# A recommender tower on one core: the steps of tiles 1 to 3 move from array tiles of 64x32 to array tiles of 64x128

## The chip, the cores and the metric

The kernel runs on one core of one Trainium2 chip. The metric is the device time of that core in microseconds. Before the change it is 838.2 us, the median of three runs (838.05 to 838.85). A profiled execution is told of by its span, which runs from the first to the last instruction; its own time is a little longer.

## The reference

For each of 2048 batch rows, 32 embedding rows of 64 numbers are looked up, one from each of 32 tables. Then:

```python
z     = sum(x, axis=-1)                                     # 32 numbers a batch row
outer = einsum('bpd,pde,bpe->bp', x[:, II], kernels, x[:, JJ])   # all 496 pairs i < j
h = concat([z, outer, dense_ctx])                           # 544 wide
h = relu(h @ W_top1 + b_top1)                               # 512
h = relu(h @ W_top2 + b_top2)                               # 256
y = h @ W_top3
```

Every pair of fields has its own 64x64 matrix, so nearly all the arithmetic is `x_i^T K_ij x_j` for 496 pairs. Everything is in float32.

## The kernel before

**Tiling.** The batch is cut into five tiles of 128, 384, 512, 512 and 512 rows (`WIDTHS`, line 11), worked through one after the other. Two fields side by side are a couple; a couple of a tile is gathered from the tables (POOL, line 384), transposed on TensorE by a matmul with the identity (line 611), and copied by ScalarE to `xt`, where a field's 64 numbers lie on 64 partitions and the batch rows along the free dimension.

**A step** (`do_step`, line 615) handles four pairs as two units. Unit 0 multiplies a field that lies on partitions 0 to 63 with the matrices of two target fields; unit 1 does the same for a field on partitions 64 to 127. The contraction has 64 rows, the result 128 columns (two targets of 64), written to `y[:, h, :]`, one PSUM bank for each unit. The function `step_columns` (line 81) says how many of the 128 columns one matmul takes: 128 in a tile that is under 256 wide (tile 0), 32 in the others. With 32 the loop on line 627 issues four column pieces for two units, eight matmuls a step; with 128 it issues two. A float32 matmul appears in the trace as two loads of weights and two MATMUL records, so these are 16 and 4 records a step. A tile has 124 steps.

VectorE multiplies a step's `y` with the target fields (line 576) into `prod`. The **sums** (`sum_group`, line 636) then add up the 64 products of each pair, as matmuls of a strip of ones against `prod`: contraction 64, 32 output columns, that is 64x32 array tiles in every batch tile, eight MATMUL records a step. Steps and sums go in groups of four steps (in tile 0, where four steps share one PSUM buffer, of 16). The **MLP** (`mlp1`, `mlp2`, `mlp3`) uses all 128 rows and 128 columns of the array, but for line 686, which takes 64 rows by 128 columns, and line 723, which has one column.

**Order.** The order of the work is written out by hand (`PLAN`, lines 186 to 205) and every engine walks through the same list. For a tile it is: a group of steps, then the sums of the group before, then the next group. The sums of a tile's last group stand after the first group of the next tile. Other work of TensorE stands ahead of given steps: transposes of couples (`visits`, `visits_ahead`), transposes of the field sums (step 76) and the MLP of the tile before (`mlp_steps`). A group begins at a step number that four divides. Where those numbers fall, in tiles 1, 2 and 3:

- ahead of the first step of a group (after the sums): tile 1 at steps 4, 8, 12, 44, 56, 72, 76, 100, 112 (9 groups); tile 2 at 4, 12, 20, 24, 28, 40, 56, 72, 76, 84, 100, 116 (12 groups); tile 3 at 4, 8, 12, 20, 28, 36, 56, 72, 76, 84, 100, 116 (12 groups)
- in the middle of a group: tile 1 at steps 14 and 26, tile 2 at step 2

A tile has 31 groups, so the other 60 of the 93 groups of tiles 1 to 3 begin straight after sums.

**Waits.** PSUM has three buffers `y` (`Y_SLOTS`), taken in the order of the plan; a step takes a buffer when VectorE has read it three uses earlier (`take_y`, line 590).

Of the kernel before, what the change touches and what calls it, by code (L numbers as in the profile page):

```python
# [4 lines left out]
P = 128  # L5
# [5 lines left out]
WIDTHS = [128, 384, 512, 512, 512]  # L11
TILES = len(WIDTHS)
# [4 lines left out]
Y_SLOTS = 3  # L17
GROUP_SLOTS = [4] * TILES
PROD_SLOTS = 8
SPLIT_WIDTH = 256  # L20
SETS = COUPLES // 4
QUADRANTS = 4
STRIPS = 32
# [56 lines left out]

def step_columns(t):

    return 32 if WIDTHS[t] >= SPLIT_WIDTH else P


def groups(t):
# [186 lines left out]
def tower_program(nc, dense, ids, tables, pair_k, w1, w1z, b1, w2, b2, w3, out):  # L273
# [4 lines left out]
    with ExitStack() as ctx:  # L278
# [310 lines left out]
        def _(pe):  # L589
# [25 lines left out]
            def do_step(t, d):  # L615
                units = units_of(STEPS[d])

                pe.wait_ge(act_read, copied(t, max(units[0][0], units[1][0]) // 2))
                if t == 0 and (d == 0 or k_chunk(d) != k_chunk(d - 1)):

                    pe.wait_ge(k_loaded[k_chunk(d)], 16)
                if d % pack(t) == 0:
                    take_y(y_use("step", t, d))
                y = y_part(t, d)
                w = WIDTHS[t]
                size = step_columns(t)
                for first in range(0, P, size):
                    columns = slice(first, first + size)
                    for h in range(2):
                        part = slice(DIM * h, DIM * h + DIM)  # L630
                        last = nc.tensor.matmul(y[columns, h, :], kw[part, d, columns],  # L631
                                                xt[part, slot_of(t, units[h][0] // 2), 0:w], start=True, stop=True)
                if d % pack(t) == pack(t) - 1:
                    last.then_inc(y_full, 1)
# [166 lines left out]
```

## Time and profile before

| | |
|---|---|
| time, median of three runs | 838.2 us (838.05 to 838.85) |
| profiled execution: its own time | 837.65 us |
| profiled execution: span | 835.9 us |
| TensorE busy (share of the span) | 809.3 us (97%) |
| VectorE busy | 620.5 us (74%) |
| ScalarE busy | 142.5 us (17%) |
| GpSimd busy | 484.1 us (58%) |
| instructions | 30329, of them 13964 matmul records on TensorE |

PE is TensorE's matmul records, PEld its weight loads, DVE VectorE, ACT ScalarE, POOL GpSimd. An operation is written as out<-in with the program's names; `64*32 64x512` on a matmul means 64 rows by 32 columns of the array, and 64 partitions by 512 elements of moving data. Matmuls are pipelined: the duration of one record includes its way through the array, and the next begins well before it ends, so what a matmul costs is read from the pieces of the chain of waits, which lie end to end, and not from the mean of its records.

### The profile page before, as it was taken

What the parts mean: (1) busy time and instruction counts of PE and PEld (TensorE: products, weight loads), DVE (VectorE), ACT (ScalarE), POOL (GpSimd) and SP (SyncE); (2) the same over time, 40 slices, a digit from 0 to 9 for tenths busy, and PEclk for the clock granted to TensorE, in tenths of its full rate; (3) what the DMA queues carried; (4) which work ended last, traced back from release to release, by engine and by line L of the source; (5) the groups of instructions that cost most, each with busy time, mean ns of one, the idle gap of its engine ahead of it and who ended that gap; (6) DMA issues with size and microseconds to landing.
All of it is one profiled execution on the core that took longest, in us unless ns stands there. A gap on an engine that the chain in (4) does not pass through costs nothing.

```text
span 835.9 us, 30329 instructions
## 1 busy us (share of the span) xinstructions
PE 809.3 (97%) x13964; PEld 347.5 (42%) x13964; DVE 620.5 (74%) x658; ACT 142.5 (17%) x219; POOL 484.1 (58%) x518
## 2 busy tenths in 40 slices
PE   2999999999999999999999999999999999999998
PEld 1777645554544333333333333333333333333333
DVE  1767488888864789888855588988855688988850
ACT  1213122020300320120210320020111212011002
POOL 6777777777777777777777677767743440000000
PEclk9999999999999999999999999999999999999999
DMA  8611111111111111111111111111100000000000
GB/s 325 215 31 32 28 30 30 30 31 30 30 28 27 28 29 29 31 29 29 27 28 28 24 27 29 29 26 29 29 17 14 15 20 2 2 2 2 2 2 0
DMA packets 24375, 29.24 MB, mean 35 GB/s; under 512 B 13365, under 2 KB 13623, under 8 KB 24122
## 3 DMA queue, kind: packets, MB, share of 16 engines
q0 software_dynamic: 16384, 16.81, 10.3%
q1 hardware_dynamic: 7856, 10.49, 3.7%
q8 instruction: 111, 1.82, 0.9%
q14 instruction: 14, 0.11, 0.0%
q10 hardware_dynamic: 10, 0.01, 0.0%
HBM read 27.27 MB, written 0.01 MB: 33 GB/s over the span
## 4 chain that ended last, share of the span: by engine, by line
PE 94%; DMA 2%; DVE 2%; issue 1%; POOL 1%; ACT 1%; DVEq 0%; ACTq 0%
PE y L631 51%; PE accs L649 26%; PE y L611 4%; PE y L693 4%; PE y L681 3%; PE y L710 3%; DMA rows<-tbl,ids_sb 2%; DVE prod L576 2%; PE y L686 1%; POOL rows L384 1%; PE y L723 1%; ACT xt L430 0%; PE y L662 0%; DMA ids_sb<-ids 0%; DVEq L278 0%
## 5 line engine op out<-in xcount | busy, mean ns | idle before, releaser
L576 DVE TENSOR_TENSOR prod<-y,xt 128x1024 f32<-128x1024 f32 (+3 forms) x570 | 579.6, 1079 | 166.4 <-PE y L631 165.8
L384 POOL DMA_INDIRECT rows<-tbl,ids_sb x512 | 483.4, 944 | 198.4 <-issue 119.3
L631 PE MATMUL y<-xt,kw 64*32 64x512 f32 (+2 forms) x8432 | 470.8, 549 | 4.8 <-DVE prod L576 2.3
L631 PEld LDWEIGHTS y<-xt,kw 64*32 64x32 f32 (+1 forms) x8432 | 174.7, 112 | 256.1 <-issue 221.2
L649 PE MATMUL accs<-prod,ones_strip 64*32 64x512 f32 (+2 forms) x4960 | 246.2, 505 | 1.7 <-issue 1.2
L649 PEld LDWEIGHTS accs<-prod,ones_strip 64*32 64x32 f32 x4960 | 97.8, 107 | 122.6 <-issue 104.0
L430 ACT COPY xt<-y 128x1024 f32<-128x1024 f32 (+2 forms) x48 | 34.9, 728 | 349.5 <-PE y L611 349.5
L548 DVE TENSOR_REDUCE z_rows<-rows 128x8 f32<-128x512 f32 (+2 forms) x80 | 43.0, 570 | 17.7 <-DMA rows<-tbl,ids_sb 17.7
L611 PE MATMUL y<-ident,rows 128*128 128x128 f32 x256 | 39.3, 286 | 17.0 <-DMA rows<-tbl,ids_sb 17.0
L611 PEld LDWEIGHTS y<-ident,rows 128*128 128x128 f32 x256 | 28.4, 142 | 42.0 <-issue 33.0
L461 ACT COPY h_in<-accs 128x1024 f32<-128x1024 f32 (+2 forms) x10 | 8.4, 842 | 139.7 <-PE accs L649 139.7
L693 PE MATMUL y<-h_in,w_sb 128*128 128x512 f32 (+2 forms) x80 | 30.2, 521 | 0.0
L681 PE MATMUL y<-h_in,w_sb 128*128 128x512 f32 (+2 forms) x80 | 30.0, 518 | 0.0
L710 PE MATMUL y<-h,w_sb 128*128 128x512 f32 (+2 forms) x80 | 28.8, 513 | 0.0
L485 ACT ACTIVATE h<-y,b_sb 128x512 f32<-128x512 f32 (+2 forms) x20 | 10.9, 598 | 79.3 <-PE y L693 79.3
L681 PEld LDWEIGHTS y<-h_in,w_sb 128*128 128x128 f32 x80 | 13.5, 190 | 16.5 <-issue 12.4
L710 PEld LDWEIGHTS y<-h,w_sb 128*128 128x128 f32 x80 | 13.8, 190 | 15.5 <-issue 13.6
L693 PEld LDWEIGHTS y<-h_in,w_sb 128*128 128x128 f32 x80 | 13.5, 190 | 16.1 <-issue 14.2
L449 ACT COPY xt<-xt 64x1024 f32<-64x1024 f32 (+2 forms) x20 | 17.5, 876 | 0.5
L447 ACT COPY xt<-xt 64x1024 f32<-64x1024 f32 (+2 forms) x20 | 17.4, 872 | 0.5
L497 ACT ACTIVATE h<-y,b_sb 128x512 f32<-128x512 f32 (+2 forms) x10 | 5.5, 598 | 59.4 <-PE y L710 59.4
L445 ACT COPY xt<-xt 64x512 f32<-64x512 f32 (+2 forms) x20 | 10.6, 531 | 17.8 <-DVE prod L576 17.5
(22 smaller groups left out, 67.0 us busy)
## 6 DMA issues: line engine op xcount, KB each, us to landing
rows<-tbl,ids_sb POOLq DMA_INDIRECT x512
kw<-pair_k SPq DMA_DIRECT2D x14, 512.0 KB, 9.7
w_sb<-w SPq DMA_DIRECT2D x1, 1024.0 KB
w_sb<-w SPq DMA_DIRECT2D x1, 512.0 KB
kw<-pair_k SPq DMA_DIRECT2D x1, 384.0 KB
kw<-pair_k SPq DMA_DIRECT2D x1, 256.0 KB, 3.8
w1z_sb<-w1z SPq DMA_DIRECT2D x1, 256.0 KB
ids_sb<-ids SPq DMA_DIRECT2D x1, 240.0 KB, 2.7
```

The lines of the kernel that those rows point to most:

```text
L384: pool.indirect_dma_start(out=rows[:, s, c, h, :], out_offset=None, in_=tables[f], in_offset=bass.IndirectOffsetOnAxis(ap=ids_sb[:, b, f:f ...
L430: nc.scalar.copy(xt[:, s:s + count, 0:w], y_banks[u % Y_SLOTS][:, 0:count, 0:w]).then_inc(act_read, 1)
L447: nc.scalar.copy(xt[DIM:P, x0:x3 + 1:3, 0:w], xt[DIM:P, d:d + 1, 0:w].to_broadcast([DIM, 2, w])).then_inc(extra_made, 1)
L449: nc.scalar.copy(xt[0:DIM, x1:x2 + 1, 0:w], xt[0:DIM, e:e + 1, 0:w].to_broadcast([DIM, 2, w])).then_inc(extra_made, 1)
L548: nc.vector.reduce_sum(z_rows[:, 0:rowsets(t), 0, 2 * k:2 * k + 2], rows[:, n % GATHER_SLOTS, 0:rowsets(t), :, :], axis=mybir.AxisListType ...
L576: nc.vector.tensor_tensor(prod_part(t, d, n), y_part(t, d, n), x, ALU.mult).then_inc(y_read, n)
L611: last = nc.tensor.transpose(y[:, h, P * c:P * c + P], rows[:, s, c, :, :].rearrange("p h d -> p (h d)"), ident[:])
L631: last = nc.tensor.matmul(y[columns, h, :], kw[part, d, columns], xt[part, slot_of(t, units[h][0] // 2), 0:w], start=True, stop=True)
L649: last = nc.tensor.matmul(accs[32 * q:32 * q + 32, n, 0:w], ones_strip[part, STRIPS - 1 - s:2 * STRIPS - 1 - s], prod_part(t, u // 2)[part ...
L681: nc.tensor.matmul(y[:, h, 0:w], w1_sb[:, c, n, j * P:(j + 1) * P], h_in[:, c, n, 0:w], start=c == 0 and n == 0, stop=False)
L693: last = nc.tensor.matmul(y[:, h, 0:w], w1_sb[:, CHUNKS - 1, n, j * P:(j + 1) * P], h_in[:, CHUNKS - 1, n, 0:w], start=False, stop=n == 1)
L710: last = nc.tensor.matmul(y[:, j, 0:w], w2_sb[:, c, j * P:(j + 1) * P], h1[:, c, 0:w], start=c == 0, stop=c == J1 - 1)
```

## The change

`step_columns` no longer asks for the tile's width, but for its number: every tile but the last (0 to 3) takes 128 columns at once, the last takes 32. Tile 0 had 128 already and tile 4 had 32, so tiles 1, 2 and 3 (384, 512 and 512 wide) change. There a step issues two matmuls of 64 rows by 128 columns in place of eight of 64 by 32. Their operands, results and buffers are the same, as are the sums, the plan, the waits and all other engines' instructions.

```diff
-SPLIT_WIDTH = 256
...
 def step_columns(t):
 
-    return 32 if WIDTHS[t] >= SPLIT_WIDTH else P
+    return 32 if t == TILES - 1 else P
```

## Rows read from the trace of the kernel before

**Rows 1.** The page: busy time, the granted clock, the shares of the chain.
```profile
PE 809.3 (97%) x13964; PEld 347.5 (42%) x13964; DVE 620.5 (74%) x658; ACT 142.5 (17%) x219; POOL 484.1 (58%) x518
...
PEclk9999999999999999999999999999999999999999
...
PE y L631 51%; PE accs L649 26%; PE y L611 4%; PE y L693 4%; PE y L681 3%; PE y L710 3%; DMA rows<-tbl,ids_sb 2%; DVE prod L576 2%; PE y L686 1%; POOL rows L384 1%; PE y L723 1%; ACT xt L430 0%; PE y L662 0%; DMA ids_sb<-ids 0%; DVEq L278 0%
```
**Rows 2.** Stretches of L631's instructions alone, one row a tile (1 to 4).
```profile
81.34:225.25 143.91, 93.01 (x1984) 38.29 (x1992) 1.00 0.15 30
225.25:416.65 191.40, 114.51 (x1984) 35.40 (x1984) 1.00 0.15 29
416.65:612.84 196.19, 113.66 (x1985) 34.34 (x1985) 1.00 0.15 28
612.84:803.30 190.46, 112.86 (x1984) 34.37 (x1976) 1.00 0.04 8
```
**Rows 3.** Tiles 1 to 3, every engine: stretch, length; busy of PE, PEld, DVE, ACT, POOL.
```profile
81.34:612.80 531.46, 529.86 (x9388) 219.25 (x9380) 424.86 (x425) 93.03 (x129) 393.65 (x418) 1.00 0.15 29
```
**Rows 4.** Chain of waits, 380 to 440 us (tile 2 into 3): start, length, work.
```profile
389.81 3.43 PE y L631 x64
393.25 1.72 PE accs L649 x32
394.96 3.43 PE y L631 x64
...
405.26 1.02 PE y L611 x8
406.29 3.59 PE y L631 x64
409.88 1.72 PE accs L649 x32
...
422.04 3.63 PE y L681 x8
425.67 1.06 PE y L686 x4
```
**Rows 5.** VectorE in order of time, 384 to 407 us: start, length, [idle before].
```profile
395.93 4.62 DVE L576 TENSOR_TENSOR prod<-y,xt 128x1024 f32<-128x1024 f32 x4 [0.53 <-PE y L631]
405.62 1.27 DVE L548 TENSOR_REDUCE z_rows<-rows 128x8 f32<-128x512 f32 x2
```
**Rows 6.** Chain of waits after the last step, 800 to 836 us.
```profile
816.00 3.43 PE y L681 x8
819.43 1.06 PE y L686 x4
820.49 3.63 PE y L693 x8
824.12 6.88 PE y L710 x16
```
**Rows 7.** PE in order of time around 425.6 us, single records.
```profile
425.08 0.59 PE L681 MATMUL y<-h_in,w_sb 128*128 128x512 f32 x1
425.60 0.70 PE L686 MATMUL y<-z_in,w1z_sb 64*128 64x512 f32 x2
```
**Rows 8.** PE in order of time around 64.01 us (tile 0), single records.
```profile
63.77 0.31 PE L631 MATMUL y<-xt,kw 64*128 64x128 f32 x2
64.00 0.31 PE L649 MATMUL accs<-prod,ones_strip 64*32 64x128 f32 x3
```
**Rows 9.** Chain of waits in tile 0, 41 to 68 us.
```profile
51.03 1.12 PE y L631 x16
...
59.08 1.99 PE y L631 x32
```
**Rows 10.** Groups of instructions by form (mean ns of one).
```profile
L631 PE MATMUL y<-xt,kw 64*32 64x512 f32 x5952 | 341.2, 591 | 0.0
```
**Rows 11.** PE in order of time around 405.21 us, single records.
```profile
404.63 0.64 PE L649 MATMUL accs<-prod,ones_strip 64*32 64x512 f32 x8
405.20 0.33 PE L611 MATMUL y<-ident,rows 128*128 128x128 f32 x1
```

## The prediction

> **What bounds the kernel now.** I read the page first. TensorE is busy 97% of the span, the chain that ended last lies on it almost wholly (steps on L631 51%, sums on L649 26%), and the granted clock is full in all 40 slices, the higher of its two levels, 2.4 GHz [rows 1]. The reader is to see that no other engine has a comparable share: VectorE has 74%.
>
> Then I asked which stretch the change touches. Tiles 1 to 4 show some 1984 step records each, and tiles 1 to 3 run from 81.3 to 612.8 us [rows 2]. In that stretch TensorE is busy 529.9 of 531.5 us [rows 3]. So whatever lengthens TensorE's work there lengthens the kernel, and a loss has no idle time to hide in.
>
> Third, the chain inside that stretch, because it lies end to end and shows what a group of four steps costs. In the plain rhythm it is 3.43 us for the 64 records of four steps and 1.72 us for the 32 of their sums, 5.15 us together [rows 4]. Eight records run side by side, so this is 8 and 4 rounds of 0.429 us. A single matmul on the whole array, in a run of its own kind, takes the same: eight in 3.43 us, again 0.429 [rows 6]. The small array tiles therefore waste nothing: a round of eight costs what one full matmul costs. And between steps and sums, both 64x32, the chain shows no loss at all.
>
> Fourth, what it costs where the form changes. The steps after eight transposes take 3.59 instead of 3.43 us: 0.16 us to enter the 64x32 form. Line 686 (64x128, two rounds) takes 1.06 us where two rounds of 0.429 are 0.86: 0.20 us to enter the 64x128 form [rows 4, 6].
>
> Last, VectorE, which is next after TensorE: four steps cost it 4.62 us, and before each such group it waits 0.53 us for a step [rows 5]. It follows TensorE, not the other way round.
>
> **The change part by part.** *Rounds.* A step of tiles 1 to 3 has now 16 records in two rounds of eight; it will have 4 in two rounds of two, one for each half of the rows. The same array is filled for the same number of columns of moving data, so I take 0.429 us for a round as before. A 64x128 round at 512 wide stands in the trace only in line 686, too short for a rhythm. Tile 0 has the rhythm at 128 wide: 16 records more cost 1.99 - 1.12 = 0.87 us, 0.109 a round [rows 9], against 0.429/4 = 0.107. So a round of the new form loses between nothing and that difference of 0.002 us, which over 3 x 124 x 2 = 744 rounds is 0 to 1.5 us. I take 0, because the weight load, if it is what costs the 0.002, has four times as long to hide at 512. The 12 records and 12 loads that each step loses save nothing, since the round is not set by their issue: one record or eight, it is 0.429.
>
> *From steps to sums.* The sums stay at 64x32, so every group of tiles 1 to 3 now leaves the 64x128 form for them: 3 x 31 = 93 changes of form where there were none. (The sums of tile 3's last group lie behind tile 4's first group, those of tile 0's behind tile 1's, so the count is 93.) The price of entering 64x32 from another form is 0.16 us, by the steps after transposes [rows 4]. Is there a price between two forms with the same 64 rows? Tile 0 has just this change: the last pair of step records starts at 63.77 and the first sum at 64.00, 0.23 us where a round there is 0.109 [rows 8, 9], so 0.12 before the first sum has even begun. Lower bound 0.09, the wait alone at another change of form (from 425.08 to 425.60 is 0.52 against 0.429 [rows 7]); upper bound 0.25, the dearest entry I find (below). I take 0.16: 93 x 0.16 = 14.9 us.
>
> The Trainium skill, TensorEngine Tiling (Array Packing), section Key Properties, says that a change of the tiling mode, not one of the tile alone, drains the engine. Tile 0's gap agrees with it; the page gives no figure for the drain, so the sum doesn't use it.
>
> *From sums to steps.* Sixty groups begin straight after sums (93 less the 9 + 12 + 12 with other work ahead). Each of them now enters 64x128. Price 0.20 us by line 686 at the same width; lower bound 0.16, the other entry; upper 0.25, tile 0's 1.12 us for 16 records that cost 0.87 in the run [rows 9]. I take 0.20, as the nearest in width: 60 x 0.20 = 12.0 us.
>
> *From transposes or the MLP to steps.* 33 groups begin after such work, and 3 are cut in the middle by it. They enter 64x32 today for 0.16 and 64x128 afterwards for 0.20: 36 x 0.04 = 1.4 us, with 0 and 36 x (0.25 - 0.16) = 3.2 as bounds. Leaving sums or steps for that work costs the same in both kernels: the other form is entered with its drain either way.
>
> *Other engines.* VectorE gets a step's result at the same rhythm and is never asked for more: a group is to last 5.15 + 0.36 = 5.51 us, VectorE needs 4.62, so its wait grows from 0.53 to about 0.9. In a group with eight transposes TensorE spends 1.02 + 3.59 + 1.72 = 6.33 us, VectorE 4.62 + 1.27 = 5.89 [rows 4, 5]. No wait is added in the program, and nothing is queued anew. Gathers are paced by steps done, and come later with them. Tiles 0 and 4 and the tail keep their time.
>
> Sum: 14.9 + 12.0 + 1.4 = 28.3 us, on the profiled execution's 837.65 us: 865.95. The median of the runs shown is 0.55 above that execution, so 866.5 us, 3.4% slower. Bounds: 93 x 0.09 + 60 x 0.16 = 18.0 below, 93 x 0.25 + 60 x 0.25 + 3.2 + 1.5 = 43.0 above, so 856 to 881.
>
> **The rivals.** *Weight loads in the open.* With only two tiles in the array, both are busy in every round, and a load of 128 columns could have to wait until its half of the rows is idle. Price: the first pair of line 686, whose load nothing covers, lasts 0.70 us [rows 7], an ordinary 512-wide step record 0.59 [rows 10]: 0.11 a round, 744 x 0.11 = 82 us more, so 948. Against it: 16 full matmuls with loads of 128 columns and all rows busy take 6.88 us [rows 6], 0.43 each, and tile 0's rounds of two take 0.109 in all, too little for a load of 0.11 beside the work. Chance 3%.
>
> The Trainium skill, TensorE: Matmul & The Clock Gate, section The mechanism (Part 3), says that a load overlaps running matmuls only if it goes to other rows of the array, or to the background buffer of weights. Its first half alone would make this rival true; the 6.88 us above speak for the second.
>
> *Eight tiles cost more than two.* The last eight records of a sum start one after another and span 0.64 us together [rows 11], a single one lasts 0.59: a stagger of 0.05 a round, about 0.01 for two tiles. If the stagger were part of each round, the new rounds would be 0.04 shorter: 744 x 0.04 = 29.8 us back, 838.2 + 28.3 - 29.8 = 836.7, not slower. It decides where a new round is under about 0.39 us. Against it: rounds of eight already follow each other at 0.429, like single matmuls, so the staggers overlap. Chance 3%.
>
> *Cheap change of form.* Only one direction drains, or the entry into the sums hides its small load: the lower bounds without the 33 mixed groups, or 14.9 us alone, so about 850 to 857. Tile 0's two directions both cost something, but at a quarter of the width. Chance 7%.
>
> *Knock-on.* The drains set PSUM buffers or products late and TensorE begins to wait for VectorE at the head of groups: 0.2 us a group more, 93 x 0.2 = 19, so 885. VectorE's growing slack speaks against it. Chance 4%.
>
> **How the numbers follow.** The forecast has 83%, with 858 to 876 as its own range: the bounds, drawn in where several prices would all have to lie at one end. I give the same range for 8 in 10; the rivals hold the remaining 17%. A measurement of this kernel tells 0.2% (1.7 us) from no change. Slower gets 0.97; the stagger rival is split between no change (0.02) and faster (0.01).
>
> **What would show it.** In the changed kernel's chain, a plain group of tiles 2 and 3 should read about 3.64 us for steps (16 records) and 1.88 for sums (32), in place of 3.43 and 1.72; a group after transposes about 3.63 and 1.88; tile 4 unchanged at 3.43 and 1.72. VectorE should wait about 0.9 us before a group. The stretch of tiles 1 to 3 should grow from 531 to about 560 us. It is wrong if steps grow by 0.8 us a group (loads in the open), if they shrink below 3.43, or if the sums stay at 1.72.

## The result, and the profile after

The changed kernel takes 863.97 us (median of eight runs, 863.17 to 864.35), the kernel before in the same runs 838.30 us (838.01 to 838.85). The ratio is 1.0303, 95% interval 1.0292 to 1.0314: 25.7 us slower, where 28.3 was forecast. The profiled execution's span went from 835.9 to 862.9 us.

The page after, the lines that answer to [rows 1]:

```profile
PE 836.1 (97%) x9500; PEld 354.3 (41%) x9500; DVE 620.4 (72%) x658; ACT 142.5 (17%) x219; POOL 484.0 (56%) x518
...
PEclk9999999999999999999999999999999999999999
...
PE y L630 52%; PE accs L648 27%; PE y L610 4%; PE y L692 3%; PE y L680 3%; PE y L709 3%; DVE prod L575 1%; PE y L685 1%; PE y L722 1%; POOL rows L383 1%; DMA rows<-tbl,ids_sb 1%; PE y L661 0%; DMA ids_sb<-ids 0%; ACT xt L429 0%; DVEq L277 0%
```

(One line of the file is gone, so steps are L630, sums L648, transposes L610.) A third of TensorE's records went, and it is busy 27 us longer, at the same clock. A reader who looks at the count of instructions alone would expect the opposite. The stretches of the steps' records, one row a tile, answer to [rows 2]:

```profile
83.28:235.25 151.97, 93.31 (x496) 43.31 (x497) 1.00 0.15 28
235.25:435.08 199.83, 115.09 (x497) 44.40 (x497) 1.00 0.14 28
435.08:639.95 204.87, 114.82 (x497) 44.69 (x504) 1.00 0.12 23
639.95:830.01 190.06, 112.46 (x1983) 34.12 (x1976) 1.00 0.04 8
```

The first number after each stretch is its length. Tiles 1, 2 and 3 grew by 8.1, 8.4 and 8.7 us, 25.2 together; tile 4 did not. Tile 1 begins 1.9 us later: that falls into tile 0, whose code is the same and which waits for loads and gathers. With it the two profiled spans lie 27.0 apart, the medians 25.7; the 25.2 are nearly all of the latter.

The chain of waits after, in tile 2, answers to [rows 4]:

```profile
400.03 1.02 PE y L610 x8
401.06 3.63 PE y L630 x16
404.69 1.88 PE accs L648 x32
406.57 3.63 PE y L630 x16
```

and in tile 4, which has 64x32 everywhere:

```profile
709.57 3.43 PE y L630 x64
713.00 1.72 PE accs L648 x32
714.72 1.02 PE y L610 x8
715.74 3.60 PE y L630 x64
```

Read them against each other: a plain group of four steps is 3.63 instead of 3.43, its sums are 1.88 instead of 1.72. A group after transposes was dear before too (3.60 in tile 4), and is hardly dearer now.

Where the 0.16 and the 0.20 lie is seen in single records at the two borders, from steps to sums and back:

```profile
404.09 0.60 PE L630 MATMUL y<-xt,kw 64*128 64x512 f32 x2
404.62 0.61 PE L648 MATMUL accs<-prod,ones_strip 64*32 64x512 f32 x1
...
405.07 0.64 PE L648 MATMUL accs<-prod,ones_strip 64*32 64x512 f32 x8
...
405.93 0.64 PE L648 MATMUL accs<-prod,ones_strip 64*32 64x512 f32 x8
406.50 0.69 PE L630 MATMUL y<-xt,kw 64*128 64x512 f32 x1
...
407.03 0.60 PE L630 MATMUL y<-xt,kw 64*128 64x512 f32 x2
```

Three pieces make the price. First a wait: in a run of one form a round starts 0.43 us after the one ahead of it. Here the first record of the new form starts 0.52 after the last record of the old one, both at 404.62 and at 406.50 (the last of the pair starts at 404.10, the last of the eight sums at 405.93 + 0.64 - 0.59 = 405.98). That is 0.09 at each border. Second, the first round of the new form is longer: the next one starts after 0.45 us in the sums and after 0.53 in the steps, 0.02 and 0.10 more than 0.43. I read that as the first weight load, of 32 and of 128 columns, which no matmul covers. Third, the eight records of a round start one after another over 0.05 us, a pair within 0.01; at a border the new form waits for the last of them. So sums pay 0.09 + 0.02 + 0.05 = 0.16 and steps 0.09 + 0.10 + 0.01 = 0.20.

VectorE after, in answer to [rows 5]:

```profile
390.11 4.62 DVE L575 TENSOR_TENSOR prod<-y,xt 128x1024 f32<-128x1024 f32 x4 [0.89 <-PE y L630]
```

The same work, with a wait of 0.89 us ahead of it instead of 0.53: the 0.36 of the two borders is handed on to VectorE as idle time.

### The profile page after: what moved, and what is told of

It reads as the page before. It is cut to its first block, busy times and chain, and to the rows that moved or that the text cites. A ratio compares the mean times of both kernels' runs of the same rounds, so it can differ in the third digit from the quotient of the medians.

```text
span 862.9 us, 21401 instructions
## 1 busy us (share of the span) xinstructions
PE 836.1 (97%) x9500; PEld 354.3 (41%) x9500; DVE 620.4 (72%) x658; ACT 142.5 (17%) x219; POOL 484.0 (56%) x518
## 4 chain that ended last, share of the span: by engine, by line
PE 95%; DVE 1%; issue 1%; DMA 1%; POOL 1%; ACT 0%; DVEq 0%; ACTq 0%
PE y L630 52%; PE accs L648 27%; PE y L610 4%; PE y L692 3%; PE y L680 3%; PE y L709 3%; DVE prod L575 1%; PE y L685 1%; PE y L722 1%; POOL rows L383 1%; DMA rows<-tbl,ids_sb 1%; PE y L661 0%; DMA ids_sb<-ids 0%; ACT xt L429 0%; DVEq L277 0%
## 5 line engine op out<-in xcount | busy, mean ns | idle before, releaser
L630 PE MATMUL y<-xt,kw 64*32 64x512 f32 (+3 forms) x3968 | 474.1, 546 | 4.8 <-DVE prod L575 2.5
L630 PEld LDWEIGHTS y<-xt,kw 64*128 64x128 f32 (+1 forms) x3968 | 199.9, 148 | 250.9 <-issue 218.4
L648 PE MATMUL accs<-prod,ones_strip 64*32 64x512 f32 (+2 forms) x4960 | 246.4, 508 | 3.2 <-issue 2.7
L648 PEld LDWEIGHTS accs<-prod,ones_strip 64*32 64x32 f32 x4960 | 79.4, 106 | 149.5 <-issue 88.3
L610 PE MATMUL y<-ident,rows 128*128 128x128 f32 x256 | 39.2, 286 | 15.9 <-DMA rows<-tbl,ids_sb 15.8
L610 PEld LDWEIGHTS y<-ident,rows 128*128 128x128 f32 x256 | 28.5, 142 | 40.4 <-issue 34.1
```

Source lines behind the costliest of these rows:

```text
L610: last = nc.tensor.transpose(y[:, h, P * c:P * c + P], rows[:, s, c, :, :].rearrange("p h d -> p (h d)"), ident[:])
L648: last = nc.tensor.matmul(accs[32 * q:32 * q + 32, n, 0:w], ones_strip[part, STRIPS - 1 - s:2 * STRIPS - 1 - s], prod_part(t, u // 2)[part ...
```

## The experiments

The theory (A): each change of the array's form costs 0.16 to 0.20 us, and nothing else changed. The rivals: (B) a round of 64x128 is itself slower at these widths, a cost by the step; (C) TensorE's order of waits on VectorE changed.

**Sums in the steps' form.** If the border is the cause, one form on both sides must take the loss away, with the steps still at 64x128.

```diff
-        ones_strip = sb("ones_strip", [P, 63])
+        ones_strip = sb("ones_strip", [P, STRIPS - 1 + P])
...
-                for u in range(2 * first, 2 * end):
+                size = STRIPS if t == TILES - 1 else P
+                for u in range(2 * first, 2 * end, size // STRIPS):
...
-                        last = nc.tensor.matmul(accs[32 * q:32 * q + 32, n, 0:w],
+                        last = nc.tensor.matmul(accs[32 * q:32 * q + size, n, 0:w],
-                                                ones_strip[part, STRIPS - 1 - s:2 * STRIPS - 1 - s],
+                                                ones_strip[part, STRIPS - 1 - s:STRIPS - 1 - s + size],
```

> The changed kernel with the sums of tiles 0 to 3 in 64x128 array tiles too: one matmul of 128 columns for every fourth unit, so that the sums of three quarters of the pairs are left out, in as many rounds as before (4 a group). Steps and sums then have one form. Theory A (the 0.16 and 0.20 us at each change of form are the whole loss): pieces of the chain back at 3.43 and 1.72 us in tiles 1 to 3; what stays is 36 entries from transposes or MLP at 0.04 more, and about 2 us fall away in tile 0, so 835 to 840 us. Theory B (a round of 64x128 is itself slower at 384 and 512 wide, by about 0.07 us a step): 864 us as the changed kernel, or more. Theory C (stretches of TensorE are reordered by waits on VectorE): between, and VectorE's wait before a group unchanged at 0.9 us.

Measured: 836.89 us against 838.84 for the kernel before, ratio 0.9982 (0.9973 to 0.9992). Its chain in tile 2:

```profile
404.26 1.02 PE y L610 x8
405.28 3.63 PE y L630 x16
408.91 1.72 PE accs L649 x8
410.63 3.43 PE y L630 x16
```

Steps of 64x128 take 3.43 us when the sums ahead of them have their form, and 3.63 behind transposes, which don't. The sums are back at 1.72. Theory B is out: the wide tiles are no slower. The 3.63 behind transposes is also the only price of the 64x128 form that is left, entry from other work. VectorE's wait is back too, at the 0.53 us of the kernel before and not at 0.9, so theory C is out as well:

```profile
411.54 4.62 DVE L575 TENSOR_TENSOR prod<-y,xt 128x1024 f32<-128x1024 f32 x4 [0.53 <-PE y L630]
```

**Twice as many borders**, and the same groups in 64x32 as a control.

```diff
-GROUP_SLOTS = [4] * TILES
+GROUP_SLOTS = [4, 2, 2, 2, 4]
```

In the changed kernel:

> The changed kernel with groups of two steps in tiles 1 to 3, so twice as many changes of form: 186 from steps to sums, 150 from sums straight to steps. Theory A: 93 x 0.16 + 90 x 0.20 = 32.9 us more than the changed kernel, 897 us; pieces of 1.92 us for two steps and 1.02 for their sums. Theory B (cost by the step): 864 us.

In the kernel before:

> The kernel before with groups of two steps in tiles 1 to 3: the control for the run with as many groups in 64x128. Theory A: steps and sums have one form, so a border costs nothing: 838 us, within 2 us. If shorter groups cost something by themselves (waits on products, on sums), it shows here, and counts against reading the other run as changes of form.

Measured: 893.47 us with 64x128 steps, 832.69 us with 64x32; against 838.84 for the kernel before, ratios 1.0662 (1.0644 to 1.068) and 0.9933 (0.9917 to 0.995). The chain of the first:

```profile
422.27 1.92 PE y L630 x8
424.19 1.02 PE accs L648 x16
```

and of the second, at about the same time:

```profile
407.45 1.72 PE y L631 x32
409.17 0.86 PE accs L649 x16
```

Again 0.20 and 0.16, now for every two steps. Only the pair may be compared, since the control did not stay at 838: 893.47 - 832.69 = 60.8 us. By the prices of the prediction, 186 entries into the sums, 150 straight into the steps and 36 from other work are 186 x 0.16 + 150 x 0.20 + 36 x 0.04 = 61.2. The control was a miss: it gained 6 us where I expected nothing.

**Half the columns.**

```diff
-    return 32 if t == TILES - 1 else P
+    return [P, 64, 64, 64, 32][t]
```

> The changed kernel with the steps of tiles 1 to 3 in 64x64 array tiles, four matmuls a step (tile 0 stays at 64x128). Theory A: every border still changes the form. Into the sums 0.16 us as before, into the steps 0.16 to 0.18 (half the weight load of 128 columns in the open): steps' pieces about 3.60 us, sums' 1.88, 93 x 0.16 + 60 x 0.17 less 2.6 us by which the changed kernel came out under its sum = 22.5, so 861 us. If the drain came only with full 128-column tiles: 838 us. If the loss grew with the columns of a tile and not with the change: about half way, 850 us.

Measured: 860.06 us, ratio 1.0263 (1.0246 to 1.028). The chain:

```profile
408.47 3.59 PE y L630 x32
412.06 1.88 PE accs L648 x32
```

A change between 64x64 and 64x32 costs 0.16 us each way, so the second and third case, 838 and 850 us, are out: the price does not ask for full 128-column tiles, and does not halve with the columns. The steps' price is 0.04 us less than at 128 columns, and single records show where:

```profile
413.87 0.64 PE L630 MATMUL y<-xt,kw 64*64 64x512 f32 x1
...
414.35 0.61 PE L630 MATMUL y<-xt,kw 64*64 64x512 f32 x4
```

The first round of steps is 0.48 us long, 0.05 over 0.43, where it was 0.10 over with 128 columns and 0.02 with 32: this piece goes with the columns of the first weight load.

**Where the control's 6 us come from.** In tile 1 the chain of the kernel before reads:

```profile
182.76 2.72 PE y L631 x64
185.48 1.29 PE accs L649 x32
...
190.78 1.94 PE y L631 x48
192.72 0.08 issue
192.80 0.88 PE y L631 x16
```

A step is two rounds, and 32 sums are four rounds in 1.29 us, 0.322 each. Eight rounds of steps would be 2.58; they take 2.72, and at times 1.94 + 0.08 + 0.88 = 2.90, where the fourth step comes late. In the first of these groups, VectorE's first step and the weight loads of TensorE's fourth are

```profile
183.50 0.96 DVE L576 TENSOR_TENSOR prod<-y,xt 128x768 f32<-128x768 f32 x1 [0.46 <-PE y L631]
...
184.57 0.21 PEld L631 LDWEIGHTS y<-xt,kw 64*32 64x32 f32 x16 [0.57 <-issue]
```

The fourth step takes the `y` buffer of the first, since there are three. VectorE has read that buffer at 183.50 + 0.96 = 184.46, and the loads start 0.11 later. VectorE takes 0.96 us for a step here, TensorE 0.64, so TensorE runs ahead within a group and is caught at its fourth step. With groups of two in tile 1 alone, the edit `[4, 2, 4, 4, 4]`:

> The kernel before with groups of two in tile 1 alone. If the gain of the shorter groups is the wait of 0.14 us for a y buffer at the fourth step, which tile 1's chain shows in each of its 31 groups (2.72 us for four steps where eight rounds of 0.322 are 2.58): 31 x 0.14 = 4.3 us less, 834 us. If it is spread over all tiles: 836 us.

Measured: 833.34 us against 838.31, ratio 0.9944 (0.9931 to 0.9958), 5.0 us. Its chain in tile 1 has two steps in four rounds without such a loss:

```profile
182.82 1.29 PE y L631 x32
```

So most of the control's 6 us come with tile 1: 5.0 by the medians, and in the profiled execution 3.8 of the 4.3 us by which its span is shorter lie in tile 1's stretch. Not all of that is the fourth step: the kernel before also waits once for a gather in tile 1 (shown further down), and the run with groups of two does not. In tiles 2 and 3 a late fourth step happens now and then. One place in the kernel before, again VectorE's first step and the loads of TensorE's fourth:

```profile
412.71 1.22 DVE L576 TENSOR_TENSOR prod<-y,xt 128x1024 f32<-128x1024 f32 x1 [0.68 <-PE y L631]
...
414.05 0.21 PEld L631 LDWEIGHTS y<-xt,kw 64*32 64x32 f32 x16 [0.79 <-issue]
```

The first step of this group begins on TensorE at 411.39; VectorE has read it at 412.71 + 1.22 = 413.93, and the loads of the fourth step start 0.12 later. Its first round was due at 411.39 + 6 x 0.429 = 413.96. The view calls the wait issue, since no releaser was paired; the buffer's release is what the times fit. Why VectorE began this group 0.15 us later than its neighbours is open.

Groups of two in tile 4 as well, `[4, 2, 2, 2, 2]`:

> The kernel before with groups of two steps in tiles 1 to 4. Theory A1 (the 6 us that groups of two in tiles 1 to 3 gained are TensorE's wait for a y buffer at the fourth step of a group, about 0.14 us a group in tile 1, where a step is shorter on TensorE than on VectorE and three buffers run out): tile 4 is 512 wide, where the wait shows in few groups, so it adds little, but the tail has a last group of half the size: 1 to 2 us, so about 831 us. Theory A2 (the gain is a gather or an accident of tile 1): 832.7, the same as with tiles 1 to 3 alone.

Measured: 832.91 us against 838.04, ratio 0.9942 (0.9929 to 0.9956): no more than without tile 4, so A1's 1 to 2 us from the tail were a miss. A smaller last group moves sums from the tail into the tile and takes none away. The number by itself is that of A2; the buffer wait rests on the rows above and on the run with tile 1 alone.

**64x32 in tile 0 too.** The change's opposite, from the kernel before:

```diff
-    return 32 if WIDTHS[t] >= SPLIT_WIDTH else P
+    return 32
```

> The kernel before with tile 0's steps in 64x32 array tiles too, so that no tile changes the form between steps and sums. Theory A: 7 entries into the sums (0.16) and 3 straight into the steps (0.20) fall away in tile 0, about 1.7 us, part of it under waits for gathers: 836.5 to 838.3 us. If at 128 wide eight matmuls a round are bound by their issue: slower, 839 to 842 us.

Measured: 864.74 us against 838.04, ratio 1.0331 (1.031 to 1.0352). The second case named the direction, but a loss of 1 to 4 us, and it is 26.7. VectorE's first multiply of tile 1 comes at 110.4 us instead of 82.3. Who waited for whom between 20 and 110 us (us in total, times, longest):

```profile
PE y L631 <- issue: 15.7, 14, 2.4
PE accs L649 <- issue: 8.5, 7, 1.8
```

TensorE stands still 24 us in 21 pieces, waiting for no engine. In that stretch the DMA view counts 22 packets of the queue that brings instructions, against 11 in tile 0 of the kernel before, and all 21 pauses begin 0.2 to 1.9 us after the start of such a packet. I read it as TensorE eating its instructions faster than they come, where a record moves only 128 columns; that it is the loading of code was not tried by itself. A small part may be the clock: the granted clock of these 90 us is 0.96 on the mean of its two levels, 1.2 and 2.4 GHz, where tile 0 of the kernel before has 1.00. By that TensorE lost at most about 0.04 x 90 = 3.6 us.

**A price for stops.** If entering a form costs 0.16 us, then doing the MLP and the transposes of field sums at steps where couples are transposed anyway should gain. The edit, in the kernel before:

```diff
-    return (4, 4, 8, 12) if t == 1 else (4, 12, 20, 28)
+    return {1: (4, 4, 14, 26), 2: (12, 24, 40, 56)}.get(t, (8, 20, 36, 56))
...
-    work[76].append(("fields", t, 0))
+    work[{1: 100, 2: 84, 3: 84}.get(t, 76)].append(("fields", t, 0))
```

> The kernel before with the MLP and the transposes of the field sums moved to steps at which couples are transposed anyway: 14 separate stops for 128x128 work less in tiles 1 to 4 (3, 4, 4, 3). All work is done, in another order. Theory A: a stop costs one entry into 128x128 (about 0.16) and one back into 64x32 (0.16): 14 x 0.32 = 4.5 us less, 834 us. Rival: the neighbours of the merged work wait for its buffers and nothing is gained: 838 us or more.

Measured: 834.67 us against 838.04, ratio 0.9967 (0.9955 to 0.9979), 3.4 us of the 4.5. In the profiled executions tiles 1 to 4 gained 3.8 us, and 0.65 was lost ahead of tile 1, where the order of work is the same. Late groups go on in it: one behind sums, at 445.23, takes 3.62. But they cost no more than before (1.5 us in tiles 2 to 4, 1.4 in the kernel before), so what is left of the 4.5 is open.

**Together.** All three edits:

> The three together: 64x32 everywhere, groups of two in tiles 1 to 4, merged stops. If they add up: 838.5 - 1 - 7.5 - 4.5 = 825.5 us; at least 828 if the merged stops meet the shorter groups' waits.

Measured: 856.93 us, ratio 1.0226 (1.0212 to 1.024), a miss, with tile 0's loss in it. Without that one:

> The kernel before with the two edits that gained, tile 0 left as it was: groups of two in tiles 1 to 3 and merged stops. If they add up: 838 - 5.5 - 3.4 = 829 us. If the merged stops took away the same waits as the shorter groups: 832 us.

Measured: 829.44 us against 838.31, ratio 0.9895 (0.988 to 0.991): 8.9 us, the two gains add up. This kernel beats both, with all steps of the wide tiles in 64x32.

## Why the prediction was right

*The reading of the bound* held: TensorE had no idle time to hide the loss in, and what it lost the kernel lost.

*Rounds.* Taken at no difference; with one form on both sides four steps of 64x128 take the same 3.43 us. Right, and so the rivals of loads in the open (82 us) and of the stagger (30 us back) are both out: a round of two costs what a round of eight does. The open load and the stagger do exist, but once at a border and not in every round.

*From steps to sums, 0.16.* Measured 1.88 - 1.72 = 0.16. *From sums to steps, 0.20.* Measured 3.63 - 3.43 = 0.20. *From other work, 0.04 more.* Measured 3.63 - 3.59 = 0.04 at 512 wide; in tile 1 it is 2.91 after against 2.90 before. All three prices were taken from entries between other forms in the trace before, and at 512 wide they hold to the hundredth that the views show. That is more than luck, since the same pieces stand at those entries: line 686's first pair starts 0.52 us after the record ahead of it and lasts 0.70 [rows 7], as the first pair of a step does now. With both directions paid, the rival of a cheap change is out.

The Trainium skill, TensorEngine Tiling (Array Packing), section Key Properties, says that a change of the tiling mode drains TensorE. The trace agrees with it: the wait of 0.09 us stands at both borders, although both modes have 64 rows. I did not build the sum on it.

*Other engines.* VectorE's wait was to grow from 0.53 to about 0.9, and is 0.89.

*The sum* came out 2.6 us too large by the runs, 3.1 in the stretch of tiles 1 to 3 (25.2 against 28.3). The term that was mis-sized is the entry into the steps: I counted 60 groups from 3.43 to 3.63 and the others from 3.59 to 3.63, from what I wrote of the kernel before, that VectorE follows TensorE and not the other way round, and that the chain shows no loss between steps and sums. Some groups were not at that rhythm before. In tiles 2 and 3 six of the groups behind sums took 3.54 to 3.65 us, 1.0 us over in all, and three behind other work 3.66 to 3.83, 0.4 over. One of the six is the group of tile 2 whose late fourth step is shown above:

```profile
411.60 3.58 PE y L631 x64
```

After the change every undivided group of four in these two tiles takes 3.63. For those groups the border only replaced a wait, and these 1.4 us are what is missing: I had expected 9.3 and 9.2 us of the two tiles and found 8.4 and 8.7.

In tile 1 I had expected 9.8 and found 8.1. About 0.5 of this gap is one wait of the kernel before for a gather, ahead of transposes, which the changed kernel does not have:

```profile
119.12 0.55 PE L611 MATMUL y<-ident,rows 128*128 128x128 f32 x3 [0.31 <-DMA rows<-tbl,ids_sb]
```

The prediction counted no such wait, as [rows 3] show TensorE busy almost throughout. Most of the rest lies in tile 1's own late groups, some 2.90 instead of 2.72, and in its groups behind other work, which grew by 0.01 and not by 0.04. After the change the chain in tile 1 reads

```profile
185.26 2.92 PE y L630 x16
188.18 1.45 PE accs L648 x32
```

that is 0.20 and 0.16 on top of 2.72 and 1.29, and no undivided group stands out but one at the start of the tile. That the longer waits are gone because the slower borders leave VectorE more time fits its longer idle time, but was not tried by itself. Where the border comes twice as often, in the two kernels with groups of two, the prices give 61.2 us and the measured difference is 60.8. The knock-on rival had TensorE waiting more for VectorE after the change; it waits less.

## What to carry to other kernels

Price a choice of array tile by how often the form changes around it, not by how many instructions it saves: two forms that take the same time by themselves, here 64x128 and 64x32, cost 0.36 us each time one follows the other and back. To find the price, look in the trace for any border between two forms and compare the piece behind it with the same piece in the middle of a run. Where the moving data is short, try the form with few instructions first: in tile 0 the form that is free at 512 columns cost 27 us, probably through its instruction count.

## What the runs showed that was not expected

- The order of work that looked smooth had a wait in it: at 384 wide a plain group of four steps lost 0.14 us at its fourth step to three `y` buffers, and with groups of two in that tile alone the kernel was 5.0 us faster.
- The border is paid between forms with the same rows and other columns too: 0.16 us each way between 64x64 and 64x32.
- The price of a border comes apart into a wait of 0.09 us, a longer first round (0.02, 0.05 and 0.10 us for first loads of 32, 64 and 128 columns), and 0.05 us for the stagger of eight records.
- At 128 columns of moving data, 64x32 steps made TensorE stand still 24 us in tile 0 with no engine to wait for.
